# A transformer block on one core: projection pieces in all sixteen units, q two batches ahead, and one product for all modulations

### Which function is being tuned?

```python
mod = (silu(c) @ wmod).reshape(8, 6, 1, -1)
sa, ca, ga, sb, cb, gb = (mod[:, i] for i in range(6))
ga = (2 * (ga >= 0) - 1) * maximum(abs(ga), 0.25)          # gb alike
h = layernorm(x) * (1 + ca) + sa
Q, K, V = heads(h @ Wq.T + bq), heads(h @ Wk.T + bk), heads(h @ Wv.T + bv)
probs = softmax(Q @ K.T / sqrt(8))
zeroed = probs.at[..., 0].set(0.0)
combined = probs + 0.5 * (zeroed / clip(zeroed.sum(-1), 1e-9) - probs)
x = x + ga * ((combined @ V) @ Wo.T + bo)
h = layernorm(x) * (1 + cb) + sb
route_prob = softmax(h @ Ws + bs).T                         # (8, 4096)
route_vals, routes = top_k(route_prob, 512)
x = x + gb * scatter_add(routes, (gelu(h[routes] @ W1 + b1) @ W2 + b2) * route_vals)
```

### Which lines change?

In batches 1 to 7, k's two halves move from units 5 and 6 to units 0 and 1, the output projection from 3 and 4 to 2 and 3, the bound from 9 to 4, v from two halves in 7 and 8 to four tiles in 5 to 8, the test on row maxima from 11 to 8, and the second transposes from one piece in unit 10 to halves in 9 and 10. The transposes of the input and q are made two batches ahead, in units 12 to 15. VectorE's order follows, and the router's exponential is issued at unit 12. Before batch 0 one product with 8 output rows gives all modulations; VectorE works on the gates in those 8 rows, and two transfers bring them through DRAM to all partitions. The first k's bias, square and first part, and the first q's square, go to ScalarE; the remaining parts of that k go to GpSimd. The diff, cut to its core:

```diff
 # SyncE, before the batches
+            sp.wait_ge(s["mod_steps"], 6)
+            hold(sp)
+            sp.dma_start(mod_dram.rearrange("a (b k) -> (a b) k", b=B), mod_rows.rearrange("b r d -> b (r d)")
+                         ).then_inc(s["mod_row_out"], 16)
+            sp.wait_ge(s["mod_row_out"], 16)
+            for i in range(2):
+                at = slice(i * B * MOD * D // 2, (i + 1) * B * MOD * D // 2)
+                sp.dma_start(mod_b[:, :, :, :].rearrange("p b r d -> p (b r d)")[:, at],
+                             mod_dram[:, at].to_broadcast([P, B * MOD * D // 2])).then_inc(s["mod_in_b"], 16)
...
 # ScalarE
-            for b in range(B):
-                act.wait_ge(s["mod_done"], b + 1)
-                nc.scalar.activation(mod_b[:, b, :, :], pv_ps[:, b % 2, :].rearrange("p (c d) -> p c d", d=D), ACT.Copy
-                                     ).then_inc(s["mod_read"], 1)
+            act.wait_ge(s["qf_ready"], 1)
+            nc.scalar.activation(q_sq[:, :], qf[:, :], ACT.Square).then_inc(s["sq_ready"], 1)
+            act.wait_ge(s["cols_in"], 64)
+            act.wait_ge(s["k_done"], 2)
+            hold(act)
+            nc.scalar.activation(kf[:, :], m_ps[:, 1, :], ACT.Identity, bias=cols[:, 1:2]).then_inc(s["kf_ready"], 1)
+            act.wait_ge(s["kf_ready"], 1)
+            nc.scalar.activation(k_sq[:, :], kf[:, :], ACT.Square).then_inc(s["sq_ready"], 1)
+            nc.scalar.activation(k_parts[0][:, :], kf[:, :], ACT.Copy).then_inc(s["k_split"], 1)
...
-                if not first(b):
-                    router_exp(b.plus(-1))
+                    if u == 12 and not first(b):
+                        router_exp(b.plus(-1))
...
 # GpSimd, before the batches
+            zero(q_aug[1], stack_zeroed[1])
...
+            nc.gpsimd.tensor_tensor(k_rest[:, :], kf[:, :], k_parts[0][:, :], ALU.subtract).then_inc(s["k_split"], 1)
...
+            nc.gpsimd.tensor_copy(k_parts[1][:, :], k_rest[:, :]).then_inc(s["k_split"], 1)
...
+            nc.gpsimd.tensor_tensor(k_parts[2][:, :], k_rest[:, :], k_parts[1][:, :], ALU.subtract).then_inc(s["k_split"], 1)
             values(b0)
...
 # GpSimd, each batch
                     modulate2(pv)
+                if loads_ahead(b):
+                    rstd(ve1, rs1, mv1, b.plus(2).n, "aggr1", "ve1_done", "rstd1")
                 if not last(b):
                     values(nx)
                     residual(nx)
-                if loads_ahead(b):
-                    rstd(ve1, rs1, mv1, b.plus(2).n, "aggr1", "ve1_done", "rstd1")
...
 # VectorE, before the batches
             split(qf, q_rest, q_parts, "q_split", 0)
-            k_out(b0)
-            split_k(b0)
-            v_out(b0)
-            bound(b0)
+            dve.wait_ge(s["wv_in"], 32)
+            v_out(b0, bank=0)
+            bound(b0, bank=1)
             row_maxima(b0)
+            dve.wait_ge(s["mod_row_done"], 1)
+            nc.vector.tensor_copy(mod_rows[:, 0:4, :], pv_ps[0:B, 0, :].rearrange("b (r d) -> b r d", d=D)
+                                  ).then_inc(s["mod_read"], 1)
...
 # VectorE, each batch (new order)
+                ahead_of = b.plus(2)
+                if first(b):
                     modulate1(nx)
                 if hn:
                     q_out(nx)
                     q_square(nx)
                 if hp:
+                    pv_out(pv, 3)
+                    combine(pv, 3)
+                    attn_t_out(pv)
+                if first(b):
+                    pv_out(b, 0)
+                    combine(b, 0)
                 if hn:
                     k_out(nx)
                     k_square(nx)
+                    split_k(nx)
                 if hp:
+                    gate_y(pv)
+                    pv_out(b, 0)
+                    stats_x1(pv)
+                    combine(b, 0)
                     ln2_apply(pv)
+                    if hn:
+                        bound(nx)
+                if loads_ahead(b):
+                    ln1(ahead_of)
                 pv_out(b, 1)
+                combine(b, 1)
                 if hn:
                     v_out(nx)
+                if first(b):
+                    ln1_apply(ahead_of)
                     bound(nx)
                 if hn:
                     row_maxima(nx)
                 if hp:
+                    h2_t_out(pv, 0)
+                    if loads_ahead(b):
+                        ln1_apply(ahead_of)
                     logits(pv)
                 pv_out(b, 2)
+                combine(b, 2)
                 if loads_ahead(b):
+                    modulate1(ahead_of)
                 if hp:
                     router(pv)
...
 # TensorE, before the batches
             q_proj(b0)
             pe.wait_ge(s["mod_t_read"], 2)
-            v_proj(b0)
-            k_proj(b0)
+            k_proj(b0, bank=1)
...
+            v_proj(b0, bank=0)
...
+            bounds(b0, bank=1)
             pe.wait_ge(s["rest_in"], 32)
-            modulations(0, B // 2)
-            pe.wait_ge(s["cast_done"], 6)
-            bounds(b0)
-            modulations(B // 2, B)
+            mm(pv_ps[0:B, 0, :], silu[:, 0, :], wmod_sb[:, 2 * D:6 * D], start=True, stop=True).then_inc(s["mod_row_done"], 1)
...
 # TensorE, each batch
-                x_at, q_at, k_at, v_at, bound_at, row_at = (3, 4, 6, 8, 10, 12) if first(b) else (0, 1, 5, 7, 9, 11)
+                k_at, bound_at, v_at, row_at = (6, 10, 8, 11) if first(b) else (0, 4, 5, 8)
+                v_tiles = (range(0, 2), range(2, 4)) if first(b) else [range(i, i + 1) for i in range(T)]
...
+                    if hp and u in (2, 3):
+                        project(pv, u - 2)
...
+                    if hp and u in (9, 10):
+                        if hn and u == 9:
+                            pe.wait_ge(s["bound_read"], nx.n + 1)
+                        h2_tr(pv, u - 9)
                     if hp and u == 11:
                         route(pv)
+                    if loads_ahead(b) and u in (12, 13):
+                        x_t(b.plus(2), u - 12)
+                    if loads_ahead(b) and u in (14, 15):
+                        q_proj(b.plus(2), u - 14)
```

More of the change, by code:

```diff
@@ L64 @@
 MX = H * T + 2
+MOD = 5
 HALF_BITS, ROUNDS, RADIX, ON_ACT = 15, 5, 8, 3
@@ L127, in block_kernel @@
         h2_dram = nc.dram_tensor("h2_rows", [N, ROW], F32, kind="Internal").ap()
+        mod_dram = nc.dram_tensor("mod_rows", [1, B * MOD * D], F32, kind="Internal").ap()
         cst = sb("cst", [P, C_N])
@@ L147, in block_kernel @@
         sa_t, ca_t = sb("sa_t", [P, B]), sb("ca_t", [P, B])
-        mod_b = sb("mod_b", [P, B, 4, D])
-        gabo = sb("gabo", [P, B, D])
+        mod_b = sb("mod_b", [P, B, MOD, D])
         mhalf = sb("mhalf", [P, T])
@@ L157, in block_kernel @@
         probs = [sb(f"probs{i}", [P, HG, L]) for i in range(4)]
-        sgn = k_aug[1].rearrange("p a n -> p (a n)").bitcast(F32)[:, 0:B * 2 * D].rearrange(
-            "p (b i d) -> p b i d", i=2, d=D)
+        mod_rows = more[0:B, 0:MOD * D].rearrange("b (r d) -> b r d", d=D)
+        sgn = more[0:B, MOD * D:(MOD + 2) * D].rearrange("b (r d) -> b r d", d=D)
         x_in_sb = [sb(f"x_in_sb{i}", [P, T, D]) for i in range(2)]
@@ L253, in block_kernel @@
         m_ps = ps("m_ps", [P, 2, L])
-        names = """held w_in w_by_half mod_in rest_in late_in cast_done e_silu silu_a silu_b silu_done mod_t_done mod_t_read mod_done mod_read
-        sgn_done absmax_done ga_done cb_done gabo_done zeroed mhalf_ready v_zeroed v_ones
+        names = """held w_in cols_in wv_in mod_row_done mod_row_out mod_in_b w_by_half mod_in rest_in late_in cast_done e_silu silu_a silu_b silu_done mod_t_done mod_t_read mod_read
+        mod_steps zeroed mhalf_ready v_zeroed v_ones
         stats1 aggr1 ve1_done rstd1 xhat_ready xg_ready xt_done ht_ready q_done qf_ready k_done kf_ready v_done v_ready
@@ L365, in _ @@
                 sp.dma_start(dst, src).then_inc(s["mod_in"], 16)
[L366 to L369, removed]
+            for dst, src in ((wq_sb[:, :], wq), (wk_sb[:, :], wk)):
+                sp.dma_start(dst, src).then_inc(s["w_in"], 16)
+            for dst, src in ((cols[0:ROWS, 0:1], bq[0:P:2, :]), (cols[ROWS:P, 0:1], bq[1:P:2, :]),
+                             (cols[0:ROWS, 1:2], bk[0:P:2, :]), (cols[ROWS:P, 1:2], bk[1:P:2, :])):
+                sp.dma_start(dst, src, allow_slow_non_contiguous=True).then_inc(s["cols_in"], 16)
+            for dst, src in ((wv_sb[:, :], wv), (bv_b[:, :], bv.to_broadcast([P, D]))):
+                sp.dma_start(dst, src).then_inc(s["wv_in"], 16)
             for dst, src in ((cst[:, P:C_N], consts[:, P:C_N]), (wmod_sb[:, 2 * D:6 * D], wmod[:, 2 * D:6 * D])):
@@ L433, in _ @@
             nc.scalar.activation(silu[:, 0, :], ct_sb[:, :], ACT.Exp, scale=-1.0).then_inc(s["e_silu"], 1)
-            act.wait_ge(s["w_in"], 128)
+            act.wait_ge(s["w_in"], 32)
             for by_half, w in ((wq_by, wq_sb), (wk_by, wk_sb)):
@@ L571, in residual @@
             def residual(b):
```

(174 more changed lines are left out.)

### What did one profiled run look like?

How to read it: one execution, slowest core, us unless ns; L and a number is a source line. 1 busy time by engine, 2 the same in 40 slices (tenths; PEclk the granted TensorE clock), 3 DMA queues, 4 the chain that set the end, 5 groups by cost and what they waited for, 6 DMA issues and landing times.

```text
span 478.4 us, 7412 instructions
## 1 busy us (share of the span) xinstructions
PE 373.7 (78%) x2382; PEld 136.5 (29%) x2382; DVE 305.5 (64%) x905; ACT 311.1 (65%) x393; POOL 198.8 (42%) x190
## 2 busy tenths in 40 slices
PE   3969999899899899899999999420127896888740
PEld 2413223223233232233233122200016453443320
DVE  4785858859859859769769555679985462441100
ACT  1369999898999998999998999225504242223310
POOL 6428225325224234234235012010007678888754
PEclk9979999999999999999999999755556899788985
DMA  4502403223233133133122200131003445554422
GB/s 112 156 3 68 109 6 91 69 73 97 58 87 83 57 103 82 55 105 83 66 70 69 72 22 1 58 108 36 1 1 85 117 95 96 105 97 71 93 23 22
DMA packets 40719, 33.52 MB, mean 70 GB/s; under 512 B 4420, under 2 KB 38500, under 8 KB 40676
## 3 DMA queue, kind: packets, MB, share of 16 engines
q1 hardware_dynamic: 34532, 26.56, 19.7%
q0 software_dynamic: 6144, 6.43, 8.2%
HBM read 11.70 MB, written 8.52 MB: 42 GB/s over the span
## 4 chain that ended last, share of the span: by engine, by line
PE 36%; DVE 22%; POOL 13%; issue 12%; ACT 10%; DMA 4%; POOLq 1%; DVEq 0%; ACTq 0%
PE pv_ps L1427 15%; PE s_ps L1413 10%; ACT probs L450 10%; POOL out L699 8%; POOL qk_aug L685 4%; DVE qk_aug L1146 4%; PE m_ps L1341 2%; DVE k_rest L773 2%; PE m_ps L1437 2%; DMA out<-more,idx_out 2%; PE m_ps L1325 2%; DVE k_part L775 2%; PE m_ps L1348 2%; DVE xhat L734 2%; DVE kf L781 1%
## 5 line engine op out<-in xcount | busy, mean ns | idle before, releaser
L450 ACT ACTIVATE probs<-s_ps 128x1024 f32<-128x1024 f32 x256 | 252.7, 1024 | 25.1 <-PE s_ps L1413 24.6
L1427 PE MATMUL pv_ps<-probs,v_aug 128*32 128x512 f32 x1024 | 137.2, 608 | 0.1
L1413 PE MATMUL s_ps<-qk_aug 64*128 64x512 bf16 x512 | 100.6, 392 | 11.8 <-ACT probs L450 8.3
L1413 PEld LDWEIGHTS s_ps<-qk_aug 64*128 64x128 bf16 x512 | 24.7, 93 | 150.3 <-ACT probs L450 119.5
L699 POOL DMA_INDIRECT out<-more,idx_out x32 | 53.4, 1669 | 15.3 <-issue 8.8
L685 POOL DMA_INDIRECT qk_aug<-h_rows,idx_in x32 | 34.5, 1078 | 57.2 <-issue 54.2
L857 DVE STREAM_TRANSPOSE pv_sb<-pv_ps 128x512 f32<-128x512 f32 x32 | 22.7, 710 | 26.3 <-PE pv_ps L1427 26.0
L567 POOL TENSOR_SCALAR ve<-mv 128x4 f32<-128x4 f32 x15 | 3.4, 228 | 69.7 <-DVE mv L743 68.6
L1608 PE MATMUL pv_ps<-probs,more 128*128 128x512 f32 x56 | 31.5, 713 | 0.0
L586 POOL CAST q_part<-qf 128x512 bf16<-128x512 f32 x7 | 7.5, 1067 | 56.3 <-DVE qf L766 56.3
L1427 PEld LDWEIGHTS pv_ps<-probs,v_aug 128*32 128x32 f32 x1024 | 20.2, 108 | 30.5 <-issue 29.3
(11 more groups left out here) (202 smaller groups left out, 569.8 us busy)
## 6 DMA issues: line engine op xcount, KB each, us to landing
qk_aug<-q_part SPq DMA_DIRECT2D x48, 128.0 KB, 2.4
qk_aug<-k_part SPq DMA_DIRECT2D x48, 128.0 KB, 2.4
h_rows<-h2e SPq DMA_DIRECT2D x8, 528.0 KB, 3.2
more<-in_w SPq DMA_DIRECT2D x16, 256.0 KB, 3.5
x_in_sb<-in_x SPq DMA_DIRECT2D x8, 256.0 KB, 3.3
out<-x SPq DMA_DIRECT2D x8, 256.0 KB, 2.3
qk_aug<-h_rows,idx_in POOLq DMA_INDIRECT x32, 2.8
out<-more,idx_out POOLq DMA_INDIRECT x32, 3.4
```

What stands on the lines that cost most here:

```text
L450: nc.scalar.activation(probs[u % 4][:, 2 * half:2 * half + 2, :], s_ps[:, 2 * half:2 * half + 2, :], ACT.Exp).then_inc(s["exp_done"], 1)
L1413: ins = mm(s_ps[:, 2 * half + j, :], k_aug[b.par][rows_of, pair_of, kt * P:(kt + 1) * P], q_aug[b.par][rows_of, pair_of, :], start=True, s ...
L1427: ins = mm(pv_ps[32 * j:32 * j + VC, hg % 2, :], v_aug[b.par][:, kt, hg * HG + j, :], probs[u % 4][:, j, :], start=kt == 0, stop=kt == T - ...
```

### How long did it take before?

| | before |
|---|---|
| time, median of 3 runs | 479.22 us (478.39 to 479.82) |
| time of the profiled execution | 480.21 us |
| its span | 478.4 us |
| TensorE matmul, busy | 373.7 us (78%) |
| ScalarE, busy | 311.1 us (65%) |
| VectorE, busy | 305.5 us (64%) |
| GpSimd, busy | 198.8 us (42%) |
| exponentials (L450), 256 of them | 252.7 us busy, 25.1 us idle before them |
| mean granted TensorE clock | 0.895 |

### What was expected?

The prediction saw TensorE and ScalarE nearly meeting in the attention stage, with some waiting for VectorE. From 479.2 us it took 8 us for six batches and 3.5 us at the start, giving 468 us, range 462 to 475.

### Faster or slower?

The kernel now needs 0.64% more time.

| | before | after |
|---|---|---|
| time, median | 477.58 us (7 runs, 476.81 to 479.82) | 481.17 us (7 runs, 480.18 to 482.6) |
| ratio after to before, 95% interval | | 1.0064 (1.0045 to 1.0083) |
| span of the profiled execution | 478.4 us | 479.7 us |
| first exponential | 26.70 us | 25.94 us |
| batch 0, first exponential to first exponential | 34.41 us | **41.23 us** |

The change makes the kernel slower by 0.64%. The batch times are differences of the starts of the exponentials in the trace. Up to the last exponential the kernel after is 305.29 - 302.10 = 3.19 us later, near the difference of the medians, 3.59 us.

A forecast was written before the change was run, and what follows sets the result against it.

The forecast's parts named there:

- six batches that gain: Attention stage: about 1.3 us saved in each of six batches by spreading TensorE's work, 8 us in all.
- The way to the other side: Batches' units 8 and 9: TensorE waits for VectorE's late bound, 3 us instead of 0.7, giving 486 us; slower had 0.08.
- Filling the empty units: Units 12 to 15 of a batch: transposes and q of the batch after next refill about 0.9 us a batch.
- The wait ahead of the second transposes: Units nine to eleven: TensorE's wait for VectorE's maximum, some 0.7 us a batch, part of it expected to stay.
- The start: Before batch 0: k's work moved to ScalarE and GpSimd brings the first scores about 3.5 us sooner.
- After the attention nothing changes: The part behind the attention: no change in time expected.

### Why was the prediction wrong?

The prediction was 468 us with a range of 462 to 475, from 479.2 less 8 us in the steady batches and 3.5 us at the start. The kernel took 481.17 us, 0.64% more than before. The direction was wrong, by one step that was left out and two terms that were too large.

**Main cause: in batch 0 TensorE stands at the flag of the next batch.** VectorE works this flag out from the bound, and TensorE tests it to see whether row maxima are needed. The change made VectorE take the bound behind a group's sums, v's bias and batch 2's normalisation, and moved TensorE's test one unit earlier. The flag came at 56.5 us instead of 54.1; TensorE, with nothing in its order ahead of the test, did nothing from 53.4 to 57.75 us, and then ran at a granted clock of 0.53 for some 6 us, where eight products took 1.86 instead of 0.99 us. Batch 0 grew from 34.41 to 41.23 us: about 4.1 us in the unit of the stand, the rest in the units behind it. With this order undone in batch 0 alone (and the test a unit later, as it was), the changed kernel took 476.87 us, 0.26% less than the kernel before; with the late bound alone put into the kernel before, that took 483.65 us, 1.1% more. Of the 6.82 us that batch 0 grew, undoing the order took back 4.86; the other 1.96 stayed in units 12 to 15, which now hold transposes and q of batch 2, and where q waits 1.27 us for its modulated input. The prediction counted batch 0 as one of six batches that gain, those that have a batch two ahead. It read VectorE's new order for the steady batches and never for batch 0, whose order the diff writes out separately. The way to the other side that it named was the right mechanism, VectorE late with the flag, but placed in the steady batches at units 8 and 9, where none of it appeared, and priced without the clock.

**Filling the empty units: right in direction, too large in size.** The prediction said that units 12 to 15 cost 1.88 us because ScalarE paces them, that a unit without a piece is 1.65 us of TensorE, and that spreading would save 1.3 us a batch. It saved 0.51 us (34.95 to 34.44), over batches 1 to 6 together 3.4 us instead of 8 in six batches. The time in which TensorE stands idle did shrink by 1.01 of these 1.3 us (in batch 4 from 1.46 to 0.45). The mis-sized term is the pieces: the prediction took the work as unchanged by cutting it, and TensorE's busy time grew by 0.49 us a batch, from 33.49 to 33.98. A v piece of one tile took 0.42 us, where two tiles take 0.64. With v put back into two pieces in the changed kernel TensorE was busy for 33.59 us, so v has 0.39 us of the growth, which leaves 0.10 for the rest, the halved transposes; their times in the chain, 0.37 for a half beside 0.59 for the whole, would give more. That the spreading itself pays was shown by the same run: a batch took 0.39 us more there, 34.83 in the mean. I had expected no difference, from counting the pieces alone.

The wait ahead of the second transposes did go, but two others came, for which the prediction had no term. The first output projection waits 0.18 us for the transposed attention, and the exponentials of unit 4 now start 2.53 instead of 2.27 us after those of unit 3. In unit 12 ScalarE stands 0.49 us around the router's exponential, which the change brings forward from the end of the batch: it waits 0.36 us for VectorE's logits. These two are read from the trace; no run put them back.

**The start: 3.5 us expected, 0.76 us found.** The prediction moved k's work off VectorE and took the scores to follow. Two things stood in the way. GpSimd's clearing of a stack, which the change brings forward to 12.16 us, held VectorE until 14.0 us, so q's parts came 1.0 us later than before; with the clearing put back q's bias ended at 12.9 us and the scores came 1.25 us sooner, 2.0 us ahead of the kernel before. And SyncE issues the twelve transfers of q and k one after the other, 8.6 us from 14.60 to 23.2 us, so that finishing k earlier than that gives nothing by itself; this is read from the trace, where k's first issue at 18.57 us follows q's last, and no run changed it. The narrow product for all modulations and their way through DRAM did not hold the first scores up: those wait for the last transfer into the same stacks, the shift, issued at 23.22 us behind the twelve.

**After the attention nothing changes:** that held as far as the profiles tell, with 174.4 us after and 176.3 us before, inside what the same code took in other executions here.

Together, up to the last exponential: -0.76 (start) + 6.82 (batch 0) - 3.37 (batches 1 to 6) + 0.50 (batch 7) = +3.19 us, beside 3.59 us between the medians. The 0.50 us of batch 7 are ScalarE's stand at the router's exponential of the batch before, from 299.13 to 299.63 us; in the kernel before it came behind the attention's last exponential.

### What carries over to other kernels?

Where a schedule has a first pass with an order of its own, read that order engine by engine as well: a saving of half a microsecond in each of six batches was outweighed by one wait in the first. A test whose answer another engine makes should stand where the answer has long been there, because TensorE can pay for the wait twice, as here: by a stand of 4.3 us and by some 6 us at a granted clock of 0.53 behind it. When work is cut into smaller pieces to fill gaps, take the price of the small piece from a row of that size, not as a share of the large one.

### What did the runs show of the hardware?

In two places VectorE was held for as long as GpSimd cleared memory: two casts lasted 1.87 and 1.82 us beside a clearing of 1.80 us, and 0.17 us each with the clearing moved behind the first values; and an operation on 8 x 256 elements that took 1.62 us beside one clearing took 3.75 us when two stood back to back, ending just behind the second. An operation in the queue behind them waits too, as q's bias did (1.74 instead of 0.74 us), though it reads PSUM. The Trainium skill, "SBUF — State Buffer", section "SBUF: two separate sides", says that GpSimd and a VectorE instruction in a two-port mode share a pair of ports as an exclusive lock: whichever starts first keeps it for its whole instruction, and the other is blocked. If the casts are such instructions, by that rule they end with the clearing, and the trace agrees, with 13.96 us for the end of the clearing and 13.98 to 14.01 us for the casts and the bias behind them. Which of the two came first it does not settle: the recorded starts are 12.11 us for the first cast and 12.16 for the clearing.

From a flag in SBUF to the first product behind the branch on it TensorE took 1.23 us (56.52 to 57.75), none of it hidden here, where the flag came last.
